# Output matmuls as two tiles of 64 rows, scores in the middle of a step, and one conv block per row pair

### What is the reference?

```python
yc = relu(einsum('bnhw,mn->bmhw', x, w_c1) + b_c1)       # 256 -> 64 channels
c  = einsum('bmhw,nm->bnhw', yc, w_c2) + b_c2             # 64 -> 256
yd = relu(conv3x3(x, w_d1, b_d1))                         # 256 -> 64
d  = einsum('bmhw,km->bkhw', yd, w_d2) + b_d2             # 64 -> 9 taps
patches = extract_patches(x)                              # 9 shifts of x
attn = 1.0 + tanh(d[:, None, :, :, :] + c[:, :, None, :, :])
out  = einsum('bnkhw,onk->bohw', patches * attn, W)
# around it: x is group-normalised first (32 groups), and x + out is returned
```

### What was edited?

Every output matmul of 128 rows becomes two of 64 rows on the two halves of the array, and a step's outputs are done in two turns: in turn 0 the upper half adds to one output half m and the lower half to the other, in turn 1 they swap. The scores stand between the turns. The 36 conv slots stand together at step 0, ahead of the outputs; the row sums go from step 8 to 9 and the tap products from before the outputs to between the turns. Two VectorE and ScalarE tasks move (drain from step 3 to 2, m12 from step 10 to 5). The last four steps keep 128 rows.

```diff
-DRAIN_AT = 3
+DRAIN_AT = 2
-M12_AT, HIDDEN_D_AT, HIDDEN_C_AT, TAP_BIAS_AT = 10, 12, 13, 14
+M12_AT, HIDDEN_D_AT, HIDDEN_C_AT, TAP_BIAS_AT = 5, 12, 13, 14
-CONV_AT = (0, 5)
-ROW_SUMS_AT, CHANNEL_AT, TAP_PRODUCTS_AT = 8, 9, 10
+ROW_SUMS_AT, CHANNEL_AT, TAP_PRODUCTS_AT = 9, 9, 10
...
+            def outputs(g, l, n, turn):
+                k, rows = l % TAPS, output_rows(l)
+                if turn == 0:
+                    pe.wait_ge(lo_done, g + 1 + LO0)
+                else:
+                    pe.wait_ge(turned, g + 1)
+                for h in range(H):
+                    for j, (w, v) in enumerate(((wh, uh), (wh, ul), (wl, uh))):
+                        for half in range(2):
+                            m = (k + turn + half) % 2
+                            part = slice(M * half, M * half + M)
+                            first = k == 0 and turn == 0 and h == 0 and j == 0
+                            if first:
+                                pe.wait_ge(drained, 2 * (n - 1) + m + 1 + DR0)
+                            ins = nc.tensor.matmul(
+                                acc[:, m, :].rearrange("p (r c) -> p r c", c=COLS)[:, rows],
+                                w[part, h, ORDER[k], m * P:(m + 1) * P], v[part, l % 4, rows, h, :],
+                                start=first, stop=False, skip_group_check=True)
+                ins.then_inc(used if turn == 1 else turned, 1)
...
-                        if not (last and l + LEAD >= IMG):
-                            scores(g + LEAD, la, p + (1 if e + LEAD >= STEPS else 0))
                         if not final:
                             if e == 0:
                                 pe.wait_ge(dsb_done, p + 1)
-                            if e in CONV_AT:
-                                count = len(slots) // len(CONV_AT)
-                                conv_slots(p + 1, (q + 1) % PAIRS, CONV_AT.index(e) * count, count,
-                                           i + 1 if q == 2 and not last else None)
+                                conv_slots(p + 1, (q + 1) % PAIRS, 0, len(slots), i + 1 if q == 2 and not last else None)
                             if e == ROW_SUMS_AT:
                                 row_sums(p + 1)
                             if e == CHANNEL_AT:
                                 channel_slots(p + 1, 0)
                                 channel_slots(p + 1, 1)
-                            if e == TAP_PRODUCTS_AT:
-                                tap_products(p + 1)
...
-                        outputs(g, l, 2 * p + e // TAPS)
+                        if last and l + LEAD >= IMG:
+                            outputs_last(g, l)
+                            continue
+                        outputs(g, l, n, 0)
+                        scores(g + LEAD, la, p + (1 if e + LEAD >= STEPS else 0))
+                        if not final:
+                            if e == TAP_PRODUCTS_AT:
+                                tap_products(p + 1)
+                        outputs(g, l, n, 1)
```

More of the change, by code:

```diff
@@ L225, in build @@
         lo_done = sem("lo_done")
+        turned = sem("turned")
         used = sem("used")
@@ L655, in low, with drain @@
                                         ALU.subtract).then_inc(lo_done, 1)
-            def drain(p, b):
+            def drain(p, b, last=False):
                 dve.wait_ge(res_loaded, 16 * p + 16)
                 for m in range(H):
-                    if m == 0:
-                        dve.wait_ge(summed, 2 * p + b + 1)
+                    if last and m == 0:
+                        dve.wait_ge(summed, 1)
                     else:
@@ L760, in _ @@
             low(B * IMG - 1, IMG - 1)
-            drain(PAIRS * B - 1, 1)
+            drain(PAIRS * B - 1, 1, last=True)
         @block.tensor
@@ L786, in scores, with output_rows, outputs_last @@
                                      skip_group_check=True).then_inc(s_done, 1)
-            def outputs(g, l, n):
+            def output_rows(l):
                 q, e = divmod(l, STEPS)
                 b, k = divmod(e, TAPS)
-                tap = ORDER[k]
-                rows = slice(1 if q == 0 and b == 0 and tap // 3 == 0 else 0,
-                             BR - 1 if q == PAIRS - 1 and b == 1 and tap // 3 == 2 else BR)
+                dy = ORDER[k] // 3
+                return slice(1 if q == 0 and b == 0 and dy == 0 else 0,
+                             BR - 1 if q == PAIRS - 1 and b == 1 and dy == 2 else BR)
+            def outputs_last(g, l):
+                k, rows = l % TAPS, output_rows(l)
                 pe.wait_ge(lo_done, g + 1 + LO0)
                 for m in range(H):
[L798 to L802, removed]
                     for h in range(H):
[L804 to L808, removed]
+                        for w, v in ((wh, uh), (wh, ul), (wl, uh)):
+                            ins = nc.tensor.matmul(
+                                acc[:, m, :].rearrange("p (r c) -> p r c", c=COLS)[:, rows],
+                                w[:, h, ORDER[k], m * P:(m + 1) * P], v[:, l % 4, rows, h, :],
+                                start=False, stop=False, skip_group_check=True)
                     if k == TAPS - 1 and m == 0:
@@ L894, in image @@
                         la = (l + LEAD) % IMG
-                        if not (last and l + LEAD >= IMG):
-                            scores(g + LEAD, la, p + (1 if e + LEAD >= STEPS else 0))
+                        n = 2 * p + e // TAPS
                         if not final:
```

### What did one profiled run look like?

The page is one execution under the profiler, slowest core; times in us unless marked ns, Lnnn a source line. Parts: engine busy times, 40 slices in busy tenths (PEclk is TensorE's granted clock), DMA queues, the critical chain, the costliest instruction groups (busy, mean ns, idle before and its releaser), DMA issues.

```text
span 2254.8 us, 34241 instructions
## 1 busy us (share of the span) xinstructions
PE 2172.6 (96%) x11168; PEld 880.8 (39%) x11168; DVE 1806.5 (80%) x1822; ACT 1583.8 (70%) x2117; POOL 700.6 (31%) x513
## 2 busy tenths in 40 slices
PE   2599999999999999999999999999999999999998
PEld 1244444343444444444344444444444443444333
DVE  7679777897778977788877987789777897777776
ACT  1577777777776777776777767777777777776765
POOL 1533333333333333333333333233333233333100
PEclk9699999999999999999999999999999999999999
DMA  3012111201113101131101311102111201111101
GB/s 143 19 37 76 38 38 39 95 19 38 38 39 113 38 2 37 39 112 38 38 5 36 113 38 38 39 25 89 38 38 39 94 20 38 38 38 38 38 10 47
DMA packets 27755, 107.03 MB, mean 47 GB/s; under 512 B 1824, under 2 KB 2464, under 8 KB 27296
## 3 DMA queue, kind: packets, MB, share of 16 engines
q1 hardware_dynamic: 27264, 104.47, 12.7%
q10 hardware_dynamic: 288, 0.07, 0.0%
HBM read 70.98 MB, written 33.55 MB: 46 GB/s over the span
## 4 chain that ended last, share of the span: by engine, by line
PE 94%; DVE 2%; issue 2%; POOL 1%; ACT 1%; DVEq 0%; ACTq 0%; POOLq 0%
PE acc L805 66%; PE yp L826 11%; PE sc L785 8%; PE sc L781 3%; PE yp L845 2%; PE yp L854 2%; PE yp L836 1%; ACT t L397 0%; DVE bnst L557 0%; DVE u L646 0%; POOL xt L291 0%; POOL xn L313 0%; DVE ul L654 0%; DVE wpart L510 0%; DVE xt L291 0%
## 5 line engine op out<-in xcount | busy, mean ns | idle before, releaser
L397 ACT ACTIVATE t<-sc,vec 128x512 f32<-128x512 f32 x1152 | 713.1, 658 | 598.7 <-PE sc L785 497.1
L646 DVE SCALAR_TENSOR_TENSOR u<-t,xn 128x1024 f32<-128x1024 f32 x576 | 701.9, 1219 | 406.6 <-ACT t L397 404.4
L805 PE MATMUL acc<-uh,wh 128*128 128x512 f16 (+1 forms) x2304 | 873.2, 379 | 3.1 <-DVE osb L666 3.1
L805 PE MATMUL acc<-ul,wh 128*128 128x512 f16 (+1 forms) x2304 | 868.1, 377 | 0.0
L805 PE MATMUL acc<-uh,wl 128*128 128x512 f16 (+1 forms) x2304 | 868.1, 377 | 0.0
L654 DVE TENSOR_TENSOR ul<-u,uh 128x1024 f16<-128x1024 f32 x576 | 710.0, 1233 | 0.1
L291 POOL TENSOR_TENSOR xt<-xn 128x528 f32<-128x528 f32 x248 | 383.4, 1547 | 791.8 <-DVE ul L654 527.0
L404 ACT ACTIVATE uh<-u 128x1024 f16<-128x1024 f32 x576 | 609.1, 1058 | 0.5 <-PE acc L805 0.5
L296 POOL TENSOR_TENSOR xtl<-xt,xth 128x528 f16<-128x528 f32 x248 | 302.0, 1218 | 568.8 <-DVE ul L654 563.4
L805 PEld LDWEIGHTS acc<-uh,wh 128*128 128x128 f16 x2304 | 225.4, 98 | 358.4 <-issue 122.7
L805 PEld LDWEIGHTS acc<-uh,wl 128*128 128x128 f16 x2304 | 225.4, 98 | 267.0
(11 more groups left out here) (73 smaller groups left out, 825.5 us busy)
## 6 DMA issues: line engine op xcount, KB each, us to landing
xraw<-in_x_dram SPq DMA_DIRECT2D x32, 1024.0 KB, 8.9
osb<-in_x_dram SPq DMA_DIRECT2D x32, 1024.0 KB, 5.2
out_dram<-osb SPq DMA_DIRECT2D x32, 1024.0 KB, 4.0
wstage<-in_w_out_dram SPq DMA_DIRECT2D x1, 1280.0 KB, 13.9
osb<-in_w_out_dram SPq DMA_DIRECT2D x1, 1024.0 KB, 15.3
uh<-in_w_d_dram SPq DMA_DIRECT2D x1, 576.0 KB, 3.7
dsel<-in_delta_dram SPq DMA_DIRECT2D x1, 576.0 KB, 11.9
gavg<-in_group_avg_dram ACTq DMA_DIRECT2D x1, 64.0 KB, 3.5
```

Source lines behind the costliest of these rows:

```text
L397: nc.scalar.activation(t[:, :, h, :], sc[:, h, :].rearrange("p (r c) -> p r c", c=COLS), ACT.Tanh, bias=vec[:, 2 + h:3 + h]).then_inc(t_do ...
L646: nc.vector.scalar_tensor_tensor(out=u[:, l % 2].rearrange("p (r c) -> p r c", c=COLS), in0=t[:].rearrange("p r h c -> p (r h) c"), scalar ...
L805: ins = nc.tensor.matmul(into, w[:, h, tap, cols], v[:, l % 4, rows, h, :], start=(k == 0 and h == 0 and j == 0), stop=(k == TAPS - 1 and ...
```

### How long did it take before?

| | before |
|---|---|
| median of three runs | 2254.2 us |
| profiled execution | 2256.84 us, span 2254.8 us |
| mean granted TensorE clock | 0.992 of full speed |
| PE busy | 2172.6 us (96%), 11168 matmuls |
| DVE / ACT / POOL busy | 1806.5 / 1583.8 / 700.6 us |
| tanh (L397) | 1152 of 658 ns |
| gate (L646) / low part (L654) on DVE | 576 of 1219 ns / 576 of 1233 ns |
| statistics (L557) on DVE | 128 of 679 ns |

### What was expected?

TensorE's matmul stream was taken as the bound: 2254 us less 113 us of shape changes gives 2141 us, plus some 25 us of stalls gives 2166 us, range 2138 to 2222; faster by over 0.2% had 0.86.

### Did it help?

The edit cost 2.2% of the run time.

The changed kernel took 2303.5 us (median of four, 2302.8 to 2304.3) against 2255.0 us for the kernel before on the same chip: ratio 1.0215, 95% interval 1.0197 to 1.0233. It is slower by 49 us, where 2166 us had been forecast.

The account below looks back on a forecast made before the run.

Parts of the forecast that it names:

- the packing: TensorE's steady stretch: same-shape outputs and scores remove 34 shape changes per row pair, 113 us over 32 row pairs.
- a price of 0.104 us for each change of tile shape: TensorE around the score pair: starts 0.32 us apart instead of 0.216, so each shape change costs about 0.104 us.
- The forecast's way to a slower end: TensorE's row halves not fully side by side, or weight-load limited: 0.24 us a pair, 166 us lost, about 2307 us; slower 0.11.
- 25 us of stalls: Given back where ScalarE, VectorE and the single score buffer must keep up: about 3 us per image, some 25 us in all.
- the 2141 us that packing alone would give: Whole kernel: 2254 us less 113 us of shape changes, all on TensorE's path, before stalls are given back.
- the 3.5 us saved per row pair: Ordinary row pair: time removed by fewer shape changes, set against tanh's 17.0 us wait for scores.
- the 17.0 us that tanh waits for scores: Ordinary row pair before the change: tanh's wait for scores, read as far above the 3.5 us removed.
- The forecast of about 3 us of stalls per image: Row pair with the statistics: tanh waits only 11.2 us for scores, conv half at step 5 gone, so about 3 us stalls.

### Why was the prediction wrong?

**The main cause.** The 64-row tiles did make TensorE's steps denser, but the new order and the shorter, twice as dense stream opened waits that cost more: TensorE's idle time grew from 82 to 177 us. ScalarE's tanh starves because its scores stand behind blocks of other matmuls, TensorE waits in program order for VectorE's variance and then runs at half clock, and the turns of TensorE's and ScalarE's loops over the images are no longer hidden. With three edits (scores inside those blocks, the variance matmul later, TensorE's loop written out) and the 64-row tiles kept the kernel took 2222.3 us, 81 us below the changed kernel's 2303.5 and 33 us below the 2254.9 of the kernel before. Made singly they gave 23, 24 and 19 us.

**Right: the packing.** The prediction read a price of 0.104 us for each change of tile shape and expected a pair of 64-row matmuls every 0.216 us. Score and output pairs start 0.22 to 0.23 us apart after the change, and an ordinary step fell from 3.02 to 2.83 us. The Trainium skill, "TensorEngine Tiling (Array Packing)", section "Tiling Modes", says that changing the tiling mode drains the engine; the trace agrees in that a gap stands at each change, of about 0.10 us here. The forecast's way to a slower end, halves that do not run fully side by side or are held up by twice the weight loads, did not happen; that its time (2307 us) came out nearly right is chance.

**Wrong: 25 us of stalls on top of the 2141 us that packing alone would give.** This is the step that failed. The prediction set the 3.5 us saved per row pair against the 17.0 us that tanh waits for scores in an ordinary row pair, took this sum for slack, and allowed stalls of 3 us only in the row pair with the statistics. Instead of 25 us TensorE stood idle 95 us more than before, and part of its work ran at half clock. The 17.0 us are slack only where they lie. The change gathers the conv into one block of 8.3 us ahead of the scores of its step, and sums with channel matmuls ahead of those of step 9. So 7.9 of the 13.7 us that tanh now waits lie under the conv, where tanh and gate (VectorE's multiply by the result of tanh) have nothing to do. Behind the block they must follow steps of 2.83 us, with gates that start 2.55 to 2.7 us apart in the trace where nothing else holds them, and have little to catch up with. An ordinary row pair fell only from 67.8 to 66.6 us, not by 3.5; TensorE's waits for tanh there are 1.0 us of the difference. Row pair 0 even grew, from 67.1 to 68.8 us: ScalarE turns its loop one step behind the block and stands there for 3.2 us (1.63 and 1.56), and TensorE's scores wait for it. With the scores put inside these blocks, row pair 0 took 65.2 us and the ordinary one 65.7, TensorE's waits for tanh in the ordinary pair were gone, and the kernel took 2280.5 us.

**Wrong: the size of the statistics pair.** The forecast of about 3 us of stalls per image there was the right place, but the pair grew by 7.6 us, from 68.6 to 76.2. Two things were not in the sum. VectorE was busy 63.5 of 68 us in that pair before, so it had hardly room for a pair 3.5 us shorter (columns: us, busy of PE, PEld, DVE, ACT, POOL, then clock, DMA share, GB/s):

```profile
976.00:1044.00 68.00, 68.00 (x352) 27.62 (x346) 63.51 (x78) 48.98 (x66) 21.90 (x17) 1.00 0.25 93
```

And TensorE meets its variance matmul two steps after the mean: VectorE came late, and TensorE stood for 4.04 us in front of outputs that come behind it in program order, then ran at a granted clock of 0.50 for more than 3 us. With the matmul moved two steps later that pair took 71.5 us and the kernel 2279.3 us. The one conv block has a part here too: in the kernel before, with the block alone, the pair grew from 68.6 to 71.7 us.

**Missing: the loop turn.** TensorE waits about 2.65 us at the start of an image, 15.8 us in six waits, against 2.5 us in five waits before. With its loop written out the wait is gone and the kernel took 2284.3 us; with the conv block but 128-row outputs it was 0.9 us in all, and with the tiles but the order of before 15.9 us. So it is the jump, and the 64-row tiles uncover it, not the order. The Trainium skill, "Runtime: NRT & Kernel Launch", section "Instruction fetch mechanics", says that a taken branch whose target is not held locally must fetch it before execution goes on; the runs agree in that the wait goes with the jump, and the fetch itself is not seen in them. That denser instructions leave less time to hide it is an inference from the kernels with and without tiles.

**Missing: turn 1 waits for turn 0.** With the tiles alone, conv and scores where they were, the kernel took 2332.9 us: the first pair of turn 1 started 0.45 us after the last pair of turn 0, and the lost 0.23 us outweigh the 0.21 us saved. In the change the scores stand between the turns and cover this wait. The conv block, which one might have blamed for the whole loss, matters less: back in two halves it gave 2295.3 us. The two smaller moves of the change (the drain one step earlier, m12 five steps earlier) were not tested alone.

### What carries over to other kernels?

A wait summed over a stretch is slack only where it lies: before a bound engine is made faster, find what must be issued early to feed the engines behind it, and keep long blocks of other work from standing ahead of it. Look for what an engine meets in program order (a small matmul on another engine's result, a jump): here such a thing was nearly free while the engine's stream was slower (0.8 us for the variance, 2.5 us for the jump). And a change that fails may hold a gain: here three of the new waits could each be moved alone, and with all three moved the kernel with the same tiles came out 33 us below the one before.

### What did the runs show of the hardware?

- Two 64-row matmuls with two weight loads per pair hold the pace of one 128-row matmul, 0.216 us a pair, over whole steps; the number of instructions did not slow them.
- After 4.0 us almost without matmuls the granted clock fell to 0.50 (1.2 GHz), although the idle stretch itself was recorded at 1.00; it was 1.00 again from 1064 us.
- The wait alone did not tell whether the clock would fall: after 2.42 us at the loop turn it was 0.50 in the kernel with the later variance matmul, after 2.84 us at the same turn it stayed at 1.00 in the changed kernel.
- The jump of TensorE's loop showed about 0.5 us a turn with 128-row matmuls (2.5 us in five waits) and about 2.65 us with twice as many output matmuls. At the turn of ScalarE's loop tanh waited 3.2 us in the changed kernel, and not at all where it waited for scores at that place.
